# The inverse roots of the normalisations, made on ScalarE instead of GpSimd

## What was changed

The power on GpSimd goes. A helper puts the root on ScalarE at the first step of the same stage: exp(-0.5 ln(v + eps)), two dependent activations of 128x4 numbers, and the semaphore that DVE waits on counts two. The Newton step stays. The constant -0.5 on GpSimd goes with it.

```diff
+        def inverse_root(act, st, gathered, root_ready):
+
+            use_table(act, TABLE_EXP)
+            act.wait_ge(gathered.sem, gathered.at(GT + 1))
+            act.activation(st.log_var[:, :], st.var_eps[:, :], ACT.Ln).then_inc(root_ready.sem, 1)
+            act.wait_ge(root_ready.sem, root_ready.at(1))
+            act.activation(st.root[:, :], st.log_var[:, :], ACT.Exp, scale=-0.5).then_inc(root_ready.sem, 1)
+
...
-            root_ready = counting(st, "root_ready", 1)
+            root_ready = counting(st, "root_ready", 2)
...
-                dve.wait_ge(root_ready.sem, root_ready.at(1))
+                dve.wait_ge(root_ready.sem, root_ready.at(2))
...
-            def gpsimd(pool):
-                pool.wait_ge(gathered.sem, gathered.at(GT + 1))
-                pool.tensor_tensor(st.root[:, :], st.var_eps[:, :], minus_half[:, :], ALU.pow)\
-                    .then_inc(root_ready.sem, 1)
-                yield
-
             def scalar(act):
+                inverse_root(act, st, gathered, root_ready)
                 yield
                 act.wait_ge(xt_in_psum.sem, xt_in_psum.at(1))
...
-            return Stage(2, stride=stride, tensor=tensor, vector=vector, gpsimd=gpsimd, scalar=scalar)
+            return Stage(2, stride=stride, tensor=tensor, vector=vector, scalar=scalar)
...
         def normalise_rows(st):
...
-            return Stage(2, vector=vector, gpsimd=gpsimd)
+            def scalar(act):
+                inverse_root(act, st, gathered, root_ready)
+                yield
+
+            return Stage(2, vector=vector, scalar=scalar)
...
-            pool.memset(minus_half[:, :], -0.5).then_inc(ident_drawn, 1)
```

More of the change, by code:

```diff
@@ L139, in build_program @@
         ones = sb("ones", [P, P])
-        minus_half = sb("minus_half", [P, GT])
         head_rows = sb("head_rows", [P, 2, KH])
@@ L199, in __init__ @@
                 self.mean_var = own("mean_var", [P, GT, 2])
-                self.var_eps, self.root, self.step, self.rstd = (own(n, [P, GT]) for n in ("var", "root", "step", "rstd"))
+                self.var_eps, self.log_var, self.root, self.step, self.rstd = (own(n, [P, GT]) for n in ("var", "log_var", "root", "step", "rstd"))
                 self.x_norm = own("x_norm", [P, GT, P])
@@ L1141, in normalise_rows @@
             gathered, root_ready, newton, added = (
-                counting(st, n, k) for n, k in (("gathered", GT + 1), ("root_ready", 1), ("newton", 3), ("added", GT)))
+                counting(st, n, k) for n, k in (("gathered", GT + 1), ("root_ready", 2), ("newton", 3), ("added", GT)))
             def vector(dve):
@@ L1603, in draw_constants @@
                                base=0, pattern=[[-1, P]], channel_multiplier=1).then_inc(ident_drawn, 1)
-            pool.memset(minus_half[:, :], -0.5).then_inc(ident_drawn, 1)
             pool.memset(head_rows[:, :, :], 1.0).then_inc(ident_drawn, 1)
-            pool.wait_ge(ident_drawn, 4)
+            pool.wait_ge(ident_drawn, 3)
             pool.affine_select(out=head_rows[:, :, :], in_=head_rows[:, :, :], compare_op=ALU.is_ge, fill=0.0, base=0,
                                pattern=[[-HALF_P, 2], [-HD, KH]], channel_multiplier=1).then_inc(ident_drawn, 1)
-            pool.wait_ge(ident_drawn, 5)
+            pool.wait_ge(ident_drawn, 4)
             pool.affine_select(out=head_rows[:, :, :], in_=head_rows[:, :, :], compare_op=ALU.is_ge, fill=0.0, base=HD - 1,
                                pattern=[[HALF_P, 2], [HD, KH]], channel_multiplier=-1).then_inc(ident_drawn, 1)
-            pool.wait_ge(ident_drawn, 6)
+            pool.wait_ge(ident_drawn, 5)
             pool.tensor_tensor(block_rows[:, :], head_rows[:, 0, :], head_rows[:, 1, :], ALU.add).then_inc(ident_drawn, 1)
@@ L1652, in draw_masks @@
             return Stage(1, gpsimd=gpsimd)
-        DRAWN, DRAWN_FIRST = 15, 7
+        DRAWN, DRAWN_FIRST = 15, 6
         picks_32 = sb("picks_32", [P, EC * P])
```

## The program it belongs to

```python
def _layernorm(x, axis=-1, eps=1e-05):
    m = jnp.mean(x, axis=axis, keepdims=True)
    v = jnp.var(x, axis=axis, keepdims=True)
    return (x - m) / jnp.sqrt(v + eps)

x = x + L0_xattn(_layernorm(x), ctx)      # 16 heads of 8, softmax over 64 keys
x = x + L0_ffn(_layernorm(x))             # low-rank experts, top 1 of 4
x = x + L1_xattn(_layernorm(x), ctx)
x = x + L1_ffn(_layernorm(x))             # 16 gated experts (SiLU), top 4
x = x + L2_xattn(_layernorm(x), ctx)
x = x + L2_ffn(_layernorm(x))             # channel mix, sigmoid and squared ReLU
x = x + L3_xattn(_layernorm(x), ctx)
x = x + L3_ffn(_layernorm(x))             # 2 layers of local attention + gated GELU mlp,
                                          # each with one more normalisation inside
```

## Where the time went without the edit

| what | value |
|---|---|
| median of 3 runs | 586.42 us (586.39 to 586.87) |
| profiled execution, span of the slowest core | 585.5 us (cores 577.1 to 585.5) |
| PE / DVE / ACT / POOL busy | 464.8 / 379.3 / 226.5 / 146.8 us |
| POOL's powers (L369), 18 of them | 18.5 us busy, mean 1032 ns |
| ScalarE table loads, all lines | 12, 1283 ns each |
| the chain that ended last | PE 52%, DVE 29%, ACT 9%, issue 8%, POOL 1% |

### Its profile

How to read it: one execution, slowest core, us unless ns; L and a number is a source line. 1 busy time by engine, 2 the same in 40 slices (tenths; PEclk the granted TensorE clock), 3 DMA queues, 4 the chain that set the end, 5 groups by cost and what they waited for, 6 DMA issues and landing times.

```text
span 585.5 us, 10352 instructions; the slowest of 8 cores (577.1 to 585.5 us)
## 1 busy us (share of the span) xinstructions
PE 464.8 (79%) x4160; PEld 286.3 (49%) x4160; DVE 379.3 (65%) x884; ACT 226.5 (39%) x379; POOL 146.8 (25%) x196
## 2 busy tenths in 40 slices
PE   4579876689869995798958995688786986897867
PEld 2326655235645664366532563246573543565625
DVE  4547655456676447698564674889857369896562
ACT  3424531144455220354522442535451354454321
POOL 4430010200010001000130001687642029676240
PEclk9689975599987998799968996969998898898969
DMA  5780000000000000000000000000000000000000
GB/s 108 177 241 2 2 15 23 0 1 1 22 17 1 0 1 1 0 3 1 18 21 0 1 2 0 1 1 2 1 3 0 2 0 2 1 1 2 2 1 36
DMA packets 9843, 10.43 MB, mean 18 GB/s; under 512 B 3858, under 2 KB 7108, under 8 KB 9796
## 3 DMA queue, kind: packets, MB, share of 16 engines
q1 hardware_dynamic: 9796, 9.77, 6.4%
HBM read 7.67 MB, written 0.52 MB: 14 GB/s over the span
## 4 chain that ended last, share of the span: by engine, by line
PE 52%; DVE 29%; ACT 9%; issue 8%; DMA 1%; POOL 1%; SPq 0%; DVEq 0%
PE bank_s L549 9%; PE bank_o L573 4%; ACT probs_t L625 3%; DVE keys L1408 3%; DVE floored L1413 3%; PE bank_s L559 2%; PE bank_o L927 2%; PE bank_j L325 2%; PE bank_j L585 2%; DVE row_max L660 2%; PE bank_j L1302 2%; DVE probs L662 2%; PE bank_s L1471 2%; DVE keys L1401 2%; PE bank_s L908 2%
## 5 line engine op out<-in xcount | busy, mean ns | idle before, releaser
L369 POOL TENSOR_TENSOR root<-var,minus_half 128x4 f32<-128x4 f32 x18 | 18.5, 1032 | 274.6 <-DVE var L342 274.6
L549 PE MATMUL bank_s<-keys,q_half 128*64 128x512 f32 x256 | 72.3, 669 | 3.1 <-ACT probs_t L625 1.0
L625 ACT ACTIVATE probs_t<-bank_s 128x512 f32<-128x512 f32 x64 | 34.7, 594 | 63.4 <-PE bank_s L559 63.4
L660 DVE TENSOR_REDUCE row_max<-bank_s 128x16 f32<-128x1024 f32 x24 | 29.4, 1224 | 30.4 <-PE bank_s L549 30.3
L1367 POOL TENSOR_TENSOR keys<-keys 128x1024 f32<-128x1024 f32 x16 | 37.7, 2354 | 31.1 <-DVE keys L1408 31.1
L573 PEld LDWEIGHTS bank_o<-values,probs_t 128*64 128x64 f32 x1024 | 34.7, 138 | 21.2 <-issue 14.3
L325 PE MATMUL bank_j<-ident,x_norm 128*128 128x128 f32 x72 | 23.3, 424 | 25.9 <-DVE x_norm L360 16.8
L634 ACT ACTIVATE probs<-probs 128x1024 f32<-128x1024 f32 x32 | 34.0, 1062 | 19.2 <-DVE probs L662 19.2
L559 PE MATMUL bank_s<-ident,probs 128*128 128x128 f32 x256 | 33.9, 275 | 6.2 <-ACT probs L634 6.2
L573 PE MATMUL bank_o<-values,probs_t 128*64 128x18 f32 x1024 | 34.4, 210 | 5.0 <-ACT probs_t L625 5.0
L559 PEld LDWEIGHTS bank_s<-ident,probs 128*128 128x128 f32 x256 | 28.4, 141 | 10.1 <-ACT probs L634 9.9
(11 more groups left out here) (285 smaller groups left out, 997.0 us busy)
## 6 DMA issues: line engine op xcount, KB each, us to landing
w<-in_moe SPq DMA_DIRECT2D x3, 512.0 KB, 7.3
w_qkv<-in_wqkv SPq DMA_DIRECT2D x2, 768.0 KB, 7.7
keys<-k_t SPq DMA_DIRECT2D x64, 16.0 KB
w_up<-in_up SPq DMA_DIRECT2D x2, 341.0 KB, 7.9
x<-in_x_in SPq DMA_DIRECT2D x2, 256.0 KB, 4.4
ctx<-in_ctx_t SPq DMA_DIRECT2D x2, 256.0 KB, 4.8
w_lo<-in_lo SPq DMA_DIRECT2D x2, 256.0 KB, 8.2
keys<-ctx SPq DMA_DIRECT2D x32, 16.0 KB
```

The costliest lines, as they stand in the source:

```text
L549: last = pe.matmul(st.bank_s[b * S:(b + 1) * S, c, :], st.q_half[c][:, tok], st.keys[:, :, tok], start=not masked, stop=True, skip_group_c ...
L625: act.activation(st.probs_t[:, c * PAIRS // 2:(c + 1) * PAIRS // 2, :], turned_4[:, c, :, :], ACT.Copy).then_inc(pt_ready.sem, 1)
L660: dve.tensor_reduce(st.row_max[:, :], source, AX, ALU.max).then_inc(max_ready.sem, 1)
```

## Forecast, written ahead of the run

Around a normalisation the chain of latencies was taken to bound, not throughput. Losses of 5.9, 1 and 0.5 us less gains of 2, 1 and 0.6 gave +3.8, 590.2 us, rounded down for slack to 589.8, range 585.5 to 594.

## On the chip

Slower: a run takes 1.8% more time than it did.

The kernel became slower: 597.28 us median of 4 runs (596.07 to 614.62) against 586.40 (585.69 to 586.87), a ratio of 1.0175 with a 95% interval of 1.0156 to 1.0194, some 10 us. The ratio leaves out the run of 614.62 us, in which one die was disturbed, and so do the ratios of the experiments with their runs of that kind.

The account below looks back on a forecast made before the run.

Parts of the forecast that it names:

- the main mechanism: Normalisation before the channel mix: both streams' roots, with table loads, stand ahead of ScalarE's row copy and PE waits; 5.9 us lost.
- The forecast step: Roots after the mixture of experts: logarithm and exponential each draw a 1.28 us load, 3.0 us per root, for four roots.
- 5.9 us for the channel mix: Normalisation before the channel mix: the copy of normalised rows slips by nearly 6.0 us behind both roots; summed as 5.9.
- gain of 2 us for shorter waits: Where ScalarE is idle, above all the two plain normalisations: each exposed wait shrinks about 0.6 us, some 2 us back.
- The normalisation after the L1 keys: First normalisation after the L1 keys: its root queues behind the same kind of copies, without loads; 1 us lost.
- The four loads before the L2 attention: Normalisation before the L2 attention: most of its loads hide in DVE's slack; 0.5 us lost.
- Gains, forecast at 3.6 us: Whole kernel: the terms subtracted in the sum, 2 for shorter waits, 1 for the hand-made load and 0.6 more.
- the load by hand ahead of the L3 attention: Ahead of the L3 attention: the hand-made table load moves into idle time, about 1 us gained.
- 0.6 that the forecast does not price in words: A 0.6 us gain in the sum without its own explanation; the forecast also says the automatic load at L634 goes.
- 3.8: Whole kernel: net loss of 3.8 us from 5.9 + 1 + 0.5 - 2 - 1 - 0.6, giving 590.2 us.

## Afterwards

### Why the prediction was wrong, and where it was right

Forecast were 589.8 us, in a range of 585.5 to 594, and slower as the likeliest outcome. It was 597.28 us. The direction and the main mechanism were right, the size was not. "The stretch of the channel mix" is below the time from the first stream's variance ahead of the channel mix to that stream's next variance, by the median of the cores' traces: 13.56 us before and 22.9 after.

**The main cause, as forecast in kind.** Logarithm and exponential on ScalarE at the two roots ahead of the channel mix make the larger part of the loss. With the change at these two roots alone the kernel took 1.0162 times the time before (9.5 us more); with these two put back on GpSimd and the other eighteen left on ScalarE it took 1.0070 times (4.1 us more), and the stretch of the channel mix went from 22.9 back to 13.56 us on every core. The forecast step was that after the mixture of experts the program believes its combined table to be in, while an automatic load for SiLU has replaced it; each root then pays two loads of 1.28 us. The trace has exactly eight such loads at four roots, and with one load of the combined table by hand in their place the stretch took 17.0 us and the kernel 1.0110 times. The Trainium skill says in "ScalarE: Activation LUTs", section "Table sets: the hidden batching unit", that a logarithm followed by an exponential needs one load, because one set holds both. With that set loaded by hand the trace agrees, as one load then served all the roots up to the channel mix; left to the automatic loads each pair paid two, against what the page says. Its section "What ACT_TABLE_LOAD costs" gives 1283 ns for the load and about 2.66 us for a switch with a drain. Here the load is 1283 ns, it starts 0.02 us after the end of the copy ahead of it (281.03 to 281.05), and from its start to the start of the activation behind it are 1.29 us (281.05 to 282.34), so no drain is seen on either side.

**Right: what is held up is the queue, more than the root.** It was said that both streams' roots stand in ScalarE's order ahead of the copy of the normalised rows, which would slip by 5.9 us. It slipped from 4.47 to 10.29 us after the variance, 5.8. With GpSimd's roots in use and ScalarE's made for nobody, the copy started at 10.29 us all the same and the stretch still took some 22 us, though DVE waited no longer than before.

**The step that failed: 5.9 us for the channel mix, where it lost 9.3.** The slip of the copy was taken for the loss. Two terms were missing.
- PE's own order has the turns of the second stream's rows ahead of the first product, and these wait for the second root. PE's first product slipped by 7.2 us (5.17 to 12.4), 1.4 more than the copy. With the roots that nobody read, where the second stream's rows were early, that 1.4 was absent (10.98).
- In the gap PE's granted clock fell from 1.0 to 0.5, from 2.4 to 1.2 GHz. The two pairs of 128x512 products behind the gap took 3.68 us instead of 1.88, from their start to that of the next products, 1.8 more. On seven of the eight cores the lower level lasted 0.3 to 0.7 us beyond these products, and the rest of the stretch took 0.3 us more by the median; on the eighth, where it ended with them, the rest took no longer than before. 7.2 + 1.8 + 0.3 = 9.3 us.

With the loads removed the stretch still lost 3.4 us: 2.2 by the later first product and 1.3 by the same four products, of which part ran at 0.5. So the root's place behind the value copies and the lower clock cost something without any load.

**Missed: the mixture of experts.** The forecast names no loss there. Its gain of 2 us for shorter waits even needs one here: the two plain normalisations can give back 1.2 us, and of the other three waits of DVE for the root, 0.64 us here, 0.64 ahead of the channel mix and 1.14 behind the L1 keys, the last two were forecast to lose. But the L2 value copies stand ahead of the root on ScalarE, and it waited for them: from variance to use it took 2.34 us instead of 1.30, and 3.64 instead of 2.44 in the second stream, by the median of the cores. The stretch from this variance to the one before the L2 attention took 63.9 us instead of 62.6. With GpSimd's roots in use and ScalarE's made for nobody it took 62.9, so here, other than ahead of the channel mix, it was mostly the wait for the root that cost. The timeline before:

```profile
163.38 0.17 DVE L342 TENSOR_SCALAR var<-mean_var 128x4 f32<-128x4 f32 x1
...
164.68 0.16 DVE L347 SCALAR_TENSOR_TENSOR step<-root 128x4 f32<-128x4 f32 x1 [0.64 <-POOL root L369]
```

and after:

```profile
159.85 0.17 DVE L349 TENSOR_SCALAR var<-mean_var 128x4 f32<-128x4 f32 x1
...
160.84 1.29 ACT L442 ACTIVATE values<-bank_s 64x512 f32<-64x512 f32 x2 [2.80 <-PE bank_s L419]
162.15 0.20 ACT L303 ACTIVATE log_var<-var 128x4 f32<-128x4 f32 x1
```

The normalisation after the L1 keys, forecast to lose 1 us, lost nothing (1.31 to 1.18 us from variance to use): its copies end before the variance comes. The four loads before the L2 attention cost nothing that shows, against 0.5 forecast: the first is made in an idle stretch, the others lie under DVE's other work.

**Missed: the last two layers.** There the first stream's root stands ahead of the second stream's last copy of the local attention, and waits for its variance. The second stream's variance follows the first's by 4.58 us instead of 4.13 in either layer. Before, the copy started 0.09 us after the start of the first stream's variance:

```profile
443.45 0.17 DVE L342 TENSOR_SCALAR var<-mean_var 128x4 f32<-128x4 f32 x1
443.54 0.60 ACT L1343 ACTIVATE wide<-bank_o 128x512 f32<-128x512 f32 x1 [1.25 <-PE bank_o L1295]
```

In the changed kernel, whose variance starts at 451.93 us, it comes behind the root, 0.55 us after it:

```profile
452.13 0.20 ACT L303 ACTIVATE log_var<-var 128x4 f32<-128x4 f32 x1 [1.37 <-DVE var L349]
452.37 0.21 ACT L305 ACTIVATE root<-log_var 128x4 f32<-128x4 f32 x1
452.48 0.58 ACT L1343 ACTIVATE wide<-bank_o 128x512 f32<-128x512 f32 x1
```

Not all of this reached the end. From the first stream's variance of one layer to that of the next took 109.3 us in both kernels, and from the first of the two to DVE's last instruction the median rose by 0.6 us.

**Gains, forecast at 3.6 us, were about 1.2 where forecast.** The 3.6 were 2 for shorter waits, 1 for the load by hand ahead of the L3 attention, and 0.6 that the forecast does not price in words; the automatic load that goes is the only gain left for it. The two plain normalisations gave 0.6 us each, as priced (1.30 to 0.68 us from variance to use). The load by hand gave next to nothing back, for it had lain under PE's products and ended 0.2 us after them. The automatic load of the L2 attention had lain under PE's products too.

**Luck, both ways.** 2.4 us came back in a way that was not forecast. On most cores before, the clock stood at 0.5 for 13.7 us between the variance behind the channel mix and the L3 attention's first row maximum; on seven of eight cores after it did so for 6.8 us, and the stretch took 16.5 instead of 18.8 us. The same 16.6 us appeared on six cores of the kernel with the change at the channel mix alone. Against that, the stretch over the plain normalisations and the first layer of local attention took 88.2 us instead of 86.3. There the clock stood at 0.5 for 19.3 to 19.5 us on five of the eight cores before (86.2 to 86.3 us), for 23.1 to 26.0 us on six cores after (88.1 to 88.3 us), and for 18.8 us on the other two (85.6 us). So the longer time goes with the lower level and not with new work, though not in strict proportion: one core before had 15.1 us at 0.5 and took 87.2 us. No run moves the spells by themselves, so what they cost or gave back here is read from the traces and not shown by an experiment.

**The sum.** On the median of the cores' traces the end moved by 9.6 us, where the forecast had added up 3.8. Taken stretch by stretch: start to the first variance +0.7, from there to the mixture of experts -0.5, mixture of experts +1.4, from the L2 attention to the channel mix -0.3, channel mix +9.3, on to the L3 attention's row maximum -2.4, L3 attention +0.1, plain normalisations and first local attention +1.9, the rest +0.6. These come to 10.8 and not 9.6, because medians of stretches do not add up exactly. The channel mix makes 3.4 us of the miss; the rest is the losses and gains above that were placed or sized wrongly.

### What to carry to other kernels

Before moving a short operation to an idle engine, write down what stands right before and behind it in that engine's fixed order, for both streams: it waits for the first and holds up the second. Here two roots of 0.41 us each, and the table loads that they drew, cost 9.3 us in the one spot where value copies, two roots and the copies of the rows met. Then follow the slip one engine further, since PE's order and PE's clock made 9.3 us of a slip of 5.8. Where functions of several tables meet, load the table that holds all of them by hand after every function that replaces it; what the program believes to be loaded is not what an automatic load left there.

### What the runs showed of the hardware that I had not expected

- After PE had waited in the channel mix's normalisation, the granted clock stood at 0.5 and not at 1.0, which cost 1.8 us on the four products behind it, on every core alike (3.6 to 3.7 us against 1.9).
- Where the spells at the lower level lie changes with a shift of the program. The same instructions before the L3 attention took 18.8 us in the kernel before and 16.5 us after, though nothing in that stretch was made cheaper by as much: the clock stood at 0.5 for 13.7 us of it on most cores before and for 6.8 us after. With the channel mix's roots alone back on GpSimd, two of eight cores had 6.8 us and 16.5 us too.
- The same holds for the stretch over the first layer of local attention, which took 88.2 us with some 26 us at 0.5 on five cores, and 85.6 us with 18.8 us at 0.5 on two, in one and the same execution of the changed kernel.
- Where the clock stays at 1.0 a stretch is rigid: the 13.6 us from the variance ahead of the channel mix to the next one came out as 13.56 or 13.57 us on all sixteen cores of the two kernels that had GpSimd's roots and no ScalarE roots there, though the whole spans of these cores differ by up to 15.8 us.
